# Attention by pairs of groups: scores and weighted sums in plain fp32 in half arrays, the loops unrolled

## The diff under test

Only the attention stage changes. Two neighbouring groups (a pair) are handled together, 7 tiles of a pair at a time. Keys and queries stay whole in fp32: a transpose of 128 columns of the context gives one group's 64 dimensions on partitions 0 to 63 and the other's on 64 to 127. The scores are plain fp32 matmuls over 64 partitions each, one group in the upper half of the array's rows and one in the lower, written alternately. The weighted sum is plain fp32 too, 64 output columns for each group, in the left and the right half of the array, with the raw context as weights and the transposed probabilities as the moving operand. So the probabilities are copied once: one group's by ScalarE, the other's by VectorE, 768 columns each. The result is turned back by transposes. Scores and transposed probabilities of both groups lie in three PSUM banks each, with one buffer. Normalizing multiplies by the gate and GpSimd adds x; the layer norm of a batch is done in one piece. The functions that cut keys, queries, values and probabilities, the exchange by DMA and the fold are gone, and the loops over pairs are written out, not `Fori` loops.

The core of it, with the removed functions and the small helpers left out:

```diff
+        xn = sb("xn", [P, 2, NJ, C])
         ctx_sb = sb("ctx_sb", [TT, 2, NT, C])
-        k_split = [sb(f"k_split{i}", [TT, NT, 2, DH], F32R) for i in range(2)]
-        values = [sb(f"values{i}", [TT, NT, 2 * DH], F32R) for i in range(2)]
-        q_split = sb("q_split", [P, NJ, 2 * DH], F32R)
-        qt = [sb(f"qt{i}", [P, QW], F32R) for i in range(2)]
-        kt = [sb(f"kt{i}", [P, 2, T], F32R) for i in range(2)]
+        kt = [sb(f"kt{i}", [P, T]) for i in range(2)]
+        qt = [sb(f"qt{i}", [P, QW]) for i in range(2)]
...
-        pt_hi = [sb(f"pt_hi{c}", [TT, CH[c], NT, P], F32R) for c in range(2)]
-        pt_lo = [sb(f"pt_lo{c}", [TT, CH[c], NT, P], F32R) for c in range(2)]
+        probs_t = [[sb(f"probs_t{c}{gg}", [TT, CH[c], NT, P]) for gg in range(2)] for c in range(2)]
...
-        s_ps = [ps(f"s_ps{i}", 1024) for i in range(2)]
-        pt_ps = [ps(f"pt_ps{i}", 512) for i in range(2)]
-        sums_ps = pt_ps[1][:, HALF * P:HALF * P + JS]
+        s_ps = ps("s_ps", 1536)
+        pt_ps = ps("pt_ps", 1536)
         o_ps = ps("o_ps", 512)
...
+        SA = {0: ((0, 512, 0), (512, T, 512)), 1: ((0, 238, 786), (238, T, 1024))}
+        SR = ((0, T), (786, 1536))
...
+            def add_x(v, c):
+                b, n = v // NPAIR, v % NPAIR
+                pool.wait_ge(normed, 2 * v + c + 1)
+                pool.tensor_tensor(x1_pair[:, tiles(c)], x1_pair[:, tiles(c)],
+                                   x_raw[:, b % 2, tiles(c), 2 * n:2 * n + 2, :], ALU.add).then_inc(added, 1)
...
+            def turn_queries(v, c):
+                b, n = v // NPAIR, v % NPAIR
+                if c == 0:
+                    pe.wait_ge(ln_out, NJ * (b + 1))
+                for i in range(CH[c]):
+                    last = pe.transpose(m_ps[:, i * P:(i + 1) * P],
+                                        xn[:, b % 2, C0[c] + i, n * P:(n + 1) * P], ident[:, :])
+                last.then_inc(kq_filled, 1)
...
+            def turn_att(v, c):
+                pe.wait_ge(att_out, 2 * v + c + 1)
+                for i in range(CH[c]):
+                    j = C0[c] + i
+                    last = pe.transpose(m_ps[:, i * P:(i + 1) * P], att_t[:, j * P:(j + 1) * P], ident[:, :])
+                last.then_inc(at_filled, 1)
...
+            def scores(u, j):
+                s, slot = u * NJ + j, u % 2
                 if j == 0:
...
+                    pe.wait_ge(kq_out, 4 * u + 3)
                 if j == CH[0]:
...
+                    pe.wait_ge(kq_out, 4 * u + 4)
+                if s:
+                    pe.wait_ge(masked[0], s)
+                    pe.wait_ge(masked[1], s)
+                for gg, k in ((0, 1), (1, 1), (0, 0), (1, 0)):
+                    k0, k1, at = SA[gg][k]
+                    d = slice(DH * gg, DH * (gg + 1))
+                    if gg == 1 and k == 0:
+                        pe.wait_ge(shared_bank, s + 1)
+                    last = pe.matmul(s_ps[:, at:at + k1 - k0], qt[slot][d, j * P:(j + 1) * P], kt[slot][d, k0:k1],
+                                     start=True, stop=True)
+                    if k == 0:
+                        last.then_inc(scored[gg], 1)
+                    elif gg == 0:
+                        last.then_inc(shared_bank, 1)
+            def turn_probs(s, gg, part_of):
+                if part_of == 0:
+                    pe.wait_ge(expd[gg], s + 1)
+                    if s:
+                        pe.wait_ge(pt_out[1], s)
+                if gg == 1 and part_of == 1:
+                    pe.wait_ge(pt_out[0], s + 1)
+                order = ((0, 1, 2, 3), (4, 5)) if gg == 0 else ((2, 3, 4, 5), (0, 1))
+                for t in order[part_of]:
+                    last = pe.transpose(pt_ps[0:TT, (gg * NT + t) * P:(gg * NT + t + 1) * P],
+                                        probs[gg][:, t * TT:(t + 1) * TT], ident[:, :])
+                if part_of == 1:
+                    last.then_inc(turned[gg], 1)
+            def weigh(v, c, t0):
+                b, n = v // NPAIR, v % NPAIR
+                if t0 == 0:
+                    pe.wait_ge(pt_out[0], v * NJ + C0[c] + CH[c])
+                    pe.wait_ge(pt_out[1], v * NJ + C0[c] + CH[c])
+                    if v or c:
+                        pe.wait_ge(att_out, 2 * v + c)
+                for t in (t0, t0 + 1):
+                    for gg in range(2):
+                        g = 2 * n + gg
+                        last = pe.matmul(o_ps[DH * gg:DH * (gg + 1), 0:CH[c] * P],
+                                         ctx_sb[:, b % 2, t, g * DH:(g + 1) * DH], probs_t[c][gg][:, :, t, :],
+                                         start=(t == 0), stop=(t == NT - 1))
+                if t0 == NT - 2:
+                    last.then_inc(weighed, 1)
...
+                    s = u * NJ + j - 1
+                    if here:
+                        scores(u, j)
+                    if nxt:
+                        lot_mid(u, j)
+                    if 0 <= s < PAIRS * NJ:
+                        turn_probs(s, 0, 0)
+                        turn_probs(s, 0, 1)
+                        turn_probs(s, 1, 0)
+                    lot_end(u, j)
+                    if 0 <= s < PAIRS * NJ:
+                        turn_probs(s, 1, 1)
+                    if here and j >= 5:
+                        weigh(u, 0, 2 * (j - 5))
+                    if before and j == 0:
+                        weigh(u - 1, 0, 4)
+                    if before and 1 <= j <= 3:
+                        weigh(u - 1, 1, 2 * (j - 1))
...
+            def probs_out(s):
+                v, j = s // NJ, s % NJ
+                c = chunk_of(j)
+                act.wait_ge(turned[0], s + 1)
+                if v:
+                    act.wait_ge(weighed, 2 * v - 1 + c)
+                act.activation(probs_t[c][0][:, j - C0[c], :, :], pt_ps[0:TT, 0:NT * P], ACT.Copy).then_inc(pt_out[0], 1)
+            def exponentials(s, gg):
+                slot, j = (s // NJ) % 2, s % NJ
+                act.wait_ge(masked[gg], s + 1)
+                if s:
+                    act.wait_ge(turned[gg], s)
+                act.activation(probs[gg][:, :], neg_scores[gg][:, :], ACT.Exp, bias=neg_max[:, slot, j, gg:gg + 1],
+                               scale=-1.0, accum_out=row_sum[:, slot, j, gg:gg + 1]).then_inc(expd[gg], 1)
...
+            def mask_and_max(s, gg):
+                slot, j = (s // NJ) % 2, s % NJ
+                dve.wait_ge(scored[gg], s + 1)
+                if s:
+                    dve.wait_ge(expd[gg], s)
+                if gg == 0:
+                    dve.wait_ge(scored[1], s + 1)
+                dve.tensor_tensor_reduce(out=neg_scores[gg][:, :], in0=s_ps[:, SR[gg][0]:SR[gg][1]],
+                                         in1=mask_sb[:, j, :], scale=-1.0, scalar=3.0e38, op0=ALU.add,
+                                         op1=ALU.min, accum_out=neg_max[:, slot, j, gg:gg + 1]).then_inc(masked[gg], 1)
+            def probs_out(s):
+                v, j = s // NJ, s % NJ
+                c = chunk_of(j)
+                dve.wait_ge(turned[1], s + 1)
+                if v:
+                    dve.wait_ge(weighed, 2 * v - 1 + c)
+                dve.tensor_copy(probs_t[c][1][:, j - C0[c], :, :].rearrange("p t c -> p (t c)"),
+                                pt_ps[0:TT, NT * P:2 * NT * P]).then_inc(pt_out[1], 1)
+            def normalize(v, c):
+                n_t = CH[c] * 2
+                if c == 0:
+                    if v:
+                        dve.wait_ge(normed, 2 * v)
+                    dve.reciprocal(row_inv[:, :], row_sum[:, v % 2].rearrange("p j g -> p (j g)")).then_inc(inverted, 1)
+                    dve.wait_ge(inverted, v + 1)
+                dve.wait_ge(at_filled, 2 * v + c + 1)
+                if v:
+                    dve.wait_ge(xt_filled, 2 * v - 1 + c)
+                    if c == 0:
+                        dve.wait_ge(x1_stat, v)
+                dve.scalar_tensor_tensor(
+                    out=x1_pair[:, tiles(c)].rearrange("p j g d -> p (j g) d"),
+                    in0=m_ps[:, 0:CH[c] * P].rearrange("p (k d) -> p k d", d=DH), scalar=gate[:, 0:1],
+                    in1=row_inv[:, C0[c] * 2:C0[c] * 2 + n_t].unsqueeze(2).to_broadcast([P, n_t, DH]),
+                    op0=ALU.mult, op1=ALU.mult).then_inc(normed, 1)
...
+            def x1t_out(v, c):
+                dve.wait_ge(xt_filled, 2 * v + c + 1)
+                if v:
+                    dve.wait_ge(x1_stored, 32 * v)
+                dve.tensor_copy(x1t_sb[:, :, :, tiles(c)].rearrange("p r q j -> p j (r q)"),
+                                m_ps[:, 0:CH[c] * P].rearrange("p (j c) -> p j c", c=P)).then_inc(xt_out, 1)
...
+                    if j == 0 and u >= 2:
+                        x1t_out(u - 2, 1)
+                    if stat_pair(u) and j in (1, 2):
+                        next(sums)
+                    if before and j in (3, 5):
+                        normalize(u - 1, j // 5)
+                    if before and j == 6:
```

(259 more changed lines are left out.)

407 lines of the change are left out of this document (69 added, 338 removed).

## The computation

```python
x = x + tanh(g_xattn[0]) * attn(layernorm(x), ctx, mask)   # x 16 x 224 x 2048, ctx 16 x 750 x 512
x = x + tanh(g_ffn[0]) * ffn(layernorm(x))                 # block-diagonal FFN, 16 heads, 128 -> 512 -> 128

def attn(q, kv, mask):                    # 32 heads of 64, 8 groups of 4 heads share a key/value head
    scores = einsum('bsgrd,btgd->bgrst', q, kv) / sqrt(64) + mask
    return einsum('bgrst,btgd->bsgrd', softmax(scores, -1), kv)
```

## Where the time went without the edit

| what | value |
|---|---|
| time before, median of 3 runs | 3464.06 us (3460.38 to 3469.14) |
| span of the profiled execution | 3465.0 us |
| PE busy in the span | 3102.1 us (90%) |
| DVE busy | 2777.4 us (80%) |
| ACT busy | 2478.2 us (72%) |
| POOL busy | 1651.7 us (48%) |

### Its profile

The page is one execution under the profiler, slowest core; times in us unless marked ns, Lnnn a source line. Parts: engine busy times, 40 slices in busy tenths (PEclk is TensorE's granted clock), DMA queues, the critical chain, the costliest instruction groups (busy, mean ns, idle before and its releaser), DMA issues. The chain is left out here.

```text
span 3465.0 us, 71531 instructions
## 1 busy us (share of the span) xinstructions
PE 3102.1 (90%) x19644; PEld 2839.8 (82%) x19644; DVE 2777.4 (80%) x5493; ACT 2478.2 (72%) x4959; POOL 1651.7 (48%) x1463
## 2 busy tenths in 40 slices
PE   1999999999999999999999999999588888888744
PEld 1999898988989898898989889899567777777644
DVE  1888888888888888888888888888579999999711
ACT  0888888888888888888888788888455655656511
POOL 2444444444444454444444444444276677666400
PEclk9999999999999999999999999999889999999966
DMA  6131313123131322313132131311232222212199
GB/s 114 32 73 34 67 33 73 50 55 73 33 72 34 72 52 50 75 28 72 38 67 62 43 72 33 73 33 33 61 100 89 78 94 97 97 73 88 64 328 350
DMA packets 266444, 265.23 MB, mean 77 GB/s; under 512 B 127808, under 2 KB 228160, under 8 KB 258592
## 3 DMA queue, kind: packets, MB, share of 16 engines
q1 hardware_dynamic: 257760, 176.63, 23.2%
q0 software_dynamic: 4608, 58.72, 4.3%
q10 hardware_dynamic: 4032, 29.36, 2.1%
HBM read 127.41 MB, written 88.11 MB: 62 GB/s over the span
## 5 line engine op out<-in xcount | busy, mean ns | idle before, releaser
L703 DVE CUSTOM_DVE_ANT_0 neg_scores<-s_ps,mask_sb 128x750 f32<-128x750 f32 x896 | 839.7, 937 | 297.2 <-PE s_ps L455 233.3
L716 DVE TENSOR_TENSOR pt_lo<-pt_ps,pt_hi 125x384 fp32r<-125x384 f32 x1792 | 917.0, 550 | 66.6 <-ACT pt_hi L597 55.5
L597 ACT ACTIVATE pt_hi<-pt_ps 125x384 fp32r<-125x384 f32 x1792 | 798.4, 495 | 194.5 <-PE pt_ps L466 183.4
L587 ACT ACTIVATE probs<-neg_scores,neg_max 128x750 f32<-128x750 f32 x896 | 832.0, 929 | 41.1 <-DVE neg_max L703 35.5
L466 PE MATMUL pt_ps<-ident,probs 128*125 128x128 f32 x5376 | 798.1, 283 | 6.8 <-DVE pt_lo L716 1.4
L466 PEld LDWEIGHTS pt_ps<-ident,probs 128*125 128x125 f32 x5376 | 680.7, 190 | 13.8 <-issue 13.2
L454 PE MATMUL s_ps<-kt,qt 128*128 128x512 f32 (+1 forms) x1792 | 614.7, 343 | 74.6 <-DMA kt<-kt 74.6
L482 PE MATMUL o_ps<-pt_hi,values 125*128 125x512 f32 (+1 forms) x1536 | 633.9, 413 | 0.8 <-ACT att_t L611 0.8
L482 PE MATMUL o_ps<-pt_lo,values 125*128 125x512 f32 (+1 forms) x1536 | 564.8, 368 | 0.0
L455 PE MATMUL s_ps<-kt,qt 128*128 128x512 f32 (+1 forms) x1792 | 558.2, 337 | 0.0
L370 POOL TENSOR_TENSOR values<-k_split,ones 125x768 fp32r<-125x768 f32 x128 | 187.8, 1467 | 753.7 <-PE o_ps L482 725.0
(11 more groups left out here) (88 smaller groups left out, 5247.5 us busy)
## 6 DMA issues: line engine op xcount, KB each, us to landing
kt<-kt SPq DMA_DIRECT2D x256, 187.5 KB, 2.9
x_raw<-in_x_dram SPq DMA_DIRECT2D x64, 448.0 KB, 10.2
x1t_scratch<-x1t_sb SPq DMA_DIRECT2D x128, 224.0 KB, 3.1
z_in<-zt_scratch SPq DMA_DIRECT2D x28, 1024.0 KB, 16.9
out_dram<-z_out ACTq DMA_DIRECT2D x28, 1024.0 KB, 7.9
ctx_sb<-in_ctx_dram SPq DMA_DIRECT2D x16, 1500.0 KB
w_raw<-in_L_ffn_up_dram SPq DMA_DIRECT2D x16, 256.0 KB, 2.7
w_raw<-in_L_ffn_down_dram SPq DMA_DIRECT2D x16, 256.0 KB, 3.1
```

Of the source, the lines that this page charges most:

```text
L587: act.activation(probs[s % 2][:, :], neg_scores[s % 2][:, :], ACT.Exp, bias=neg_max[:, s:s + 1], scale=-1.0, accum_out=row_sum[:, s // NJ, ...
L597: act.activation(pt_hi[c][:, j - c * CH[0], half * HALF:(half + 1) * HALF, :], pt_ps[half][0:TT, 0:HALF * P], ACT.Copy).then_inc(hi_out[ha ...
L703: dve.tensor_tensor_reduce(out=neg_scores[s % 2][:, :], in0=s_ps[s % 2][:, 0:T], in1=mask_sb[:, s % NJ, :], scale=-1.0, scalar=3.0e38, op0 ...
L716: dve.tensor_tensor(pt_lo[c][at], pt_ps[half][0:TT, 0:HALF * P].rearrange("p (t c) -> p t c", c=P), pt_hi[c][at].bitcast(F32), ALU.subtrac ...
```

## Timing with the edit

New time over old: 1.0029, so close to no change.

The changed kernel takes 3472.19 us (median of 18 runs, 3469.32 to 3476.32) against 3462.61 us before (18 runs, 3456.55 to 3469.14): a ratio of 1.0029, interval 1.0022 to 1.0036. It is slower by about 10 us, where 45 us less had been forecast. The span of the profiled execution is 3472.7 us.

What follows compares the result with a forecast made beforehand. TensorE was taken to bound the attention stage: 4.28 + 0.35 + 0.4 + 0.2, about 5.25 us a pair tile against 5.35, so 448 x 0.1 or 45 us saved: 3,420 us, between 3,180 and 3,680.

Steps and rivals of the forecast that it cites:

- TensorE sets the pace: Attention stage: TensorE is busy 976 of 1,000 us before the change, with VectorE and ScalarE staying below it.
- plain fp32 in two half arrays costs what the high and low passes cost: TensorE: two groups side by side cost what two passes for each cost now; scores 2 x 0.68 us per pair tile.
- The feared case: TensorE's halves overlap only partly: fully serial adds 2.7 us a pair tile, about 4,600 us; a fifth, 3,680; slower 0.41.
- The work that remains: TensorE, per pair tile: scores, transposes and weighted sums take 4.28 us after the change, against 4.8 before.
- the sum of the losses: TensorE, per pair tile: 0.35 us, 0.4 us and 0.2 us come on top of 4.28 us of work.
- 0.35 for changes of tiling: TensorE: the second half starts late and the first ends early at every change of tiling, estimated 0.35 us.
- 0.4 for the copy: TensorE: the last two transposes of a tile wait 0.4 us for ScalarE's copy of the first six.
- 0.2 for the rest: TensorE: half of the remaining present loss stays, 0.2 us, as a tile with nothing to weigh waits for the masks.

## Review

### Why the prediction was wrong

Main cause: the change did take the forecast work off TensorE, about 0.54 us per pair tile (one tile of two groups), but waits and changes of tiling that the new single-buffered order brings ate all of it: what TensorE loses beside its work rose from 0.54 to 1.15 us per pair tile. The largest that a run took away is TensorE standing until ScalarE has copied the first group's transposed probabilities, because the last two transposes go into a PSUM bank that both groups share. With only the release of that bank brought forward (the copy cut in two) the kernel took 3329.18 us, 143 us less than the changed kernel's 3472.19 and 3.9% less than the 3465.07 us before. That the loops over pairs are written out is part of the change too; no run separates what that does.

- That TensorE sets the pace was right: it is busy 932 of 1,000 us in the attention stage, and VectorE (661) and ScalarE (564) wait for it.
- That plain fp32 in two half arrays costs what the high and low passes cost was right. Eight 512-column instructions, four to a half, take 1.87 us where one after the other they would need 3.4. The feared case, halves taking turns at about 4,600 us, did not come. The Trainium skill, TensorEngine Tiling (Array Packing), Key Properties, says that tiles work independently; the trace agrees, with the two halves' matmuls 7 ns apart.
- The work that remains, forecast at 4.28 us per pair tile against 4.8 before, was right: the trace gives 4.27 and 4.81. Single terms were off and cancelled: a transpose takes 0.109 us, not 0.095, scores 1.25 us and weighted sums 1.28 us without waits and changes of tiling, not 1.36 and 1.4.
- The step that failed is the sum of the losses, 0.35 for changes of tiling, 0.4 for the wait on the copy and 0.2 for the rest, 0.95 us per pair tile. It is 1.15, for 0.54 before; the first two terms were set too low.
  - "0.35 for changes of tiling", an estimate for which no row of the kernel before had a price, measured 0.50 by the distances in the trace: scores take 0.21 us above their columns, a lot of sums 0.16 (0.14 a tile), and transposes about 0.15 above their work where they wait for nothing. The reason given, that one half starts late, was wrong: both start together (7 ns), and the time goes at entering and leaving. The Trainium skill, TensorEngine Tiling (Array Packing), Key Properties, says that changing the tiling mode drains TensorE; the trace agrees in kind: each of the three changes in a tile adds about 0.09 us to the usual distance between two starts (0.20 for 0.11 from the transposes to the sums, 0.52 for 0.43 from the sums to the scores, 0.29 for 0.20 from the scores to the transposes), and the first distance behind a change is longer too; before, where nothing is tiled, the sums start 0.03 us after the last transpose. The run that issued the sums in two lots, not six, was to isolate this price, and was swamped by waits for VectorE (3542.76 us), so it is not shown by a change of its own.
  - "0.4 for the copy" measured 0.53 (transposes 0.68 us a tile above their work, less the 0.15). The gap ahead of the last two transposes is 0.39 of it, as forecast: the copy takes 0.81 us, and only in some tiles do other transposes run under it. Left out was that the first of the two, after the standstill, takes 0.10 us more to the next than the usual 0.11; the rest is small waits. Cutting the copy gave back 0.32 of the 0.53. The wait can't simply be dropped: the Trainium skill, PSUM — Partial Sum Buffer, PSUM bank collisions raise a hardware error, says that two engines on one bank at once are an error, which no run here shows, as every kernel waits.
  - "0.2 for the rest", put down to waits for the masks, measured 0.12 on the scores' side. The tile without weighted sums does bring a wait, but not for the masks: the second lot of query transposes waits for VectorE's normalization, which stood behind row statistics. Moved ahead of them alone, it gave 35 us (3437.50 us).
- Together the losses made 5.42 us of the 5.25 forecast for a pair tile, for 5.35 before: 45 us saved became 31 lost (0.07 x 448; by the first and the last mask the loop is 35 us longer). Not forecast was a gain of 29 us at the start, where the first exchange of keys by DMA had kept TensorE idle for 33.25 us behind the loads of the second batch. What is left of the two, with 2 us elsewhere, is 8 us between the profiled executions; the medians differ by 10.

### What to carry to other kernels

Count what a rewrite takes off the limiting engine and, apart from it, what each single buffer makes that engine wait for: a wait on the whole of a copy, where only one bank was needed, cost 0.32 us a pair tile here, three quarters of what dropping the fold saved (0.43). Release buffers in the order in which the limiting engine needs them; that kept all other orders and gave 4%, while moving work on the limiting engine under the wait only moved the wait to the next engine in the ring.

### What was not expected of the hardware

Matmuls of two half arrays run at the same time even when all of one half's are issued before the other's: 1.87 us a lot and 3478.95 us in all (one run), against 1.87 and 3472.19 alternately. The Trainium skill, TensorE: Matmul & The Clock Gate, Part 3 (The mechanism), says that matmuls start and end in strict program order; these times do not fit that across two halves, since the second half's could then start only behind the first half's and the lot would last about 3 us; the measurement decides here.

The kernel before lost clock at every new batch. Waiting for its exchange of keys, TensorE was idle for about 3 us and then ran at the lower level of the clock, 1.2 GHz (granted clock 0.54 over the stretch; timeline and windows view, before):

```profile
1010.88 0.49 PE L454 MATMUL s_ps<-kt,qt 128*128 128x512 f32 x1 [3.05 <-DMA kt<-kt]
```

```profile
1011.00:1014.50 3.50, 3.50 (x13) 3.08 (x14) 2.07 (x5) 1.52 (x3) 2.98 (x4) 0.54 0.01 2
```

This happened fourteen times between 200 and 2400 us, and not at all after the change (granted clock 1.00). So the change won that too, and lost it with the rest to the waits and changes of tiling above.
